# The last bias of a mixture-of-experts layer: added by VectorE instead of by a one-row matmul

**Profile.** The page is one execution under the profiler, slowest core; times in us unless marked ns, Lnnn a source line. Parts: engine busy times, 40 slices in busy tenths (PEclk is TensorE's granted clock), DMA queues, the critical chain, the costliest instruction groups (busy, mean ns, idle before and its releaser), DMA issues. The chain is left out here.

```text
span 2149.4 us, 36258 instructions
## 1 busy us (share of the span) xinstructions
PE 1770.1 (82%) x10514; PEld 834.1 (39%) x10516; DVE 1424.7 (66%) x2478; ACT 1111.6 (52%) x2246; POOL 382.2 (18%) x439
## 2 busy tenths in 40 slices
PE   3977899999999859648974499999999999847990
PEld 2962133333332349526962022222222222134990
DVE  5446766666663154454667989999999999254664
ACT  1533155555556525312531078888888888822450
POOL 1224000000000012326464200000000000005555
PEclk9987599999999969769987599999999999978995
DMA  5115500111100011133752111011011010001662
GB/s 189 33 33 180 137 17 16 29 30 30 30 15 1 23 30 35 35 131 105 202 166 71 19 29 25 18 26 27 18 25 27 18 25 18 1 1 40 186 192 72
DMA packets 119004, 123.75 MB, mean 58 GB/s; under 512 B 16321, under 2 KB 103617, under 8 KB 118162
## 3 DMA queue, kind: packets, MB, share of 16 engines
q1 hardware_dynamic: 105874, 92.41, 15.2%
q0 software_dynamic: 13056, 30.43, 5.1%
HBM read 76.45 MB, written 46.33 MB: 57 GB/s over the span
## 5 line engine op out<-in xcount | busy, mean ns | idle before, releaser
L511 ACT ACTIVATE a2s_probs<-a2s_ps_s 128x512 f32<-128x512 f32 x1024 | 534.8, 602 | 169.1 <-PE a2s_ps_s L421 168.0
L544 DVE TENSOR_REDUCE a2s_half_max<-a2s_ps_m 128x1 f32<-128x1024 f32 x512 | 596.6, 1217 | 33.6 <-PE a2s_ps_m L397 29.3
L511 ACT ACTIVATE a1s_probs<-a1s_ps_s 128x512 f32<-128x512 f32 x512 | 273.8, 600 | 259.6 <-PE a1s_ps_s L421 258.9
L544 DVE TENSOR_REDUCE a1s_half_max<-a1s_ps_m 128x1 f32<-128x1024 f32 x256 | 301.2, 1218 | 138.7 <-PE a1s_ps_m L397 138.7
L421 PE MATMUL a2s_ps_s<-a2s_sq,a2s_sk 64*128 64x512 f16 x1024 | 297.9, 386 | 19.9 <-ACT a2s_probs L511 18.2
L435 PE MATMUL a2s_ps_o<-a2s_probs,a2s_vh 128*32 128x512 f32 x2048 | 274.5, 608 | 0.8 <-ACT a2s_probs L511 0.7
L397 PE MATMUL a2s_ps_m<-a2s_mk,a2s_mq 64*128 64x512 f16 x1024 | 211.2, 401 | 57.1 <-DVE a2s_half_max L544 35.1
L435 PE MATMUL a1s_ps_o<-a1s_probs,a1s_vh 128*64 128x512 f32 x1024 | 248.8, 607 | 1.0 <-ACT a1s_probs L511 0.7
L421 PEld LDWEIGHTS a2s_ps_s<-a2s_sq,a2s_sk 64*128 64x128 f16 x1024 | 74.8, 93 | 321.3 <-ACT a2s_probs L511 290.7
L397 PE MATMUL a1s_ps_m<-a1s_mk,a1s_mq 96*128 96x512 f16 x512 | 171.6, 420 | 16.2 <-DMA a1s_mk<-parts_k 8.0
L421 PE MATMUL a1s_ps_s<-a1s_sq,a1s_sk 98*128 98x512 f16 x512 | 174.8, 386 | 9.0 <-ACT a1s_probs L511 9.0
(11 more groups left out here) (474 smaller groups left out, 2308.6 us busy)
## 6 DMA issues: line engine op xcount, KB each, us to landing
x_by_slot<-a1s_blank POOLq DMA_DIRECT2D x16, 512.0 KB, 12.5
m3g_x_in<-x_by_slot SPq DMA_DIRECT2D x32, 256.0 KB
y_by_expert<-m3e_y SPq DMA_DIRECT2D x32, 256.0 KB, 2.5
m4g_x_in<-x_by_slot SPq DMA_DIRECT2D x32, 256.0 KB, 3.1
y_by_expert<-m4e_y SPq DMA_DIRECT2D x32, 256.0 KB, 2.5
all_experts<-in_L_experts SPq DMA_DIRECT2D x1, 6144.0 KB, 17.5
all_experts<-in_L_w SPq DMA_DIRECT2D x1, 4104.0 KB
a2s_mq<-parts_q SPq DMA_DIRECT2D x128, 32.0 KB
```

Of the source, the lines that this page charges most:

```text
L511: act.activation(probs[:, q % SLOTS, :], ps_s[:, q % SBANKS, :], ACT.Exp, scale=scale).then_inc(exp_done, 1)
L544: dve.reduce_max(half_max[:, of, c // 2, c % 2:c % 2 + 1], ps_m[:, slot, :], AX.X).then_inc(m_used, 1)
```

**Timings so far.**

| | before |
|---|---|
| time, median of 3 runs | 2155.72 us |
| time of the profiled execution | 2151.15 us |
| its span | 2149.4 us |
| its mean granted TensorE clock | 0.907 |
| TensorE busy, of the span | 1770.1 us (82%) |
| VectorE busy | 1424.7 us (66%) |
| ScalarE busy | 1111.6 us (52%) |
| bias matmuls, L1836, in each of the two phases | 48 records, 11.6 us |
| product matmuls of the third layer, L1839, in each | 96 records, 17.1 us |

**Reference program.**

```python
def _L0_ffn_ref(hidden_states, Wr, br, W1, b1, W2, b2, W3, b3):
    x = hidden_states.reshape(-1, d)
    router_logits = x @ Wr + br
    expert_mask = jax.nn.one_hot(jnp.argmax(router_logits, axis=-1), num_experts, dtype=x.dtype)
    out = jnp.zeros_like(x)
    for e in range(num_experts):
        h = jax.nn.gelu(x @ W1[e] + b1[e], approximate=False)
        h = jax.nn.gelu(h @ W2[e] + b2[e], approximate=False)
        y = h @ W3[e] + b3[e]
        out = out + expert_mask[:, e:e + 1] * y
    return out.reshape(b, s, d)
...
x = x + 0.5 * _L0_ffn_ref(_layernorm(x, axis=-1), ...)
x = x + _L0_attn_ref(_layernorm(x, axis=-1), ...)
x = x + 0.5 * _L0_ffn_ref(_layernorm(x, axis=-1), ...)
```

**Change tried.** The bias of the third layer is no longer brought into PSUM by a matmul of a row of ones with the bias row. The bias of all experts is kept on all 128 partitions, VectorE copies the expert's [128, 128] part beside the weights, and adds it while it takes the result out of PSUM. The row of ones and its semaphore go; two waits come in.

```diff
-        b3 = [sc.sb(f"b3{i}", [1, D]) for i in range(2)]
+        b3 = [sc.sb(f"b3{i}", [P, D]) for i in range(2)]
...
-        ones = sc.sb("ones", [1, P])
...
             def third(t, par):
                 pe.wait_ge(w3_staged, t + 1)
                 pe.wait_ge(y_copied, t + 1)
-                pe.matmul(ps_y[:, par, 0:D], ones[:, :], b3[par][:, :], start=True, stop=False)
                 for f in range(F2):
                     pe.wait_ge(g2_done, t * F2 + (2 * F2 + f + 1))
                     last = pe.matmul(ps_y[:, par, 0:D], h2[par][:, f, :], w3[par][:, f, :],
-                                     start=False, stop=(f == F2 - 1))
+                                     start=(f == 0), stop=(f == F2 - 1))
...
-            pe.wait_ge(ones_set, 1)
...
-            dve.memset(ones[:, :], 1.0).then_inc(ones_set, 1)
...
             def stage3(t, par, e):
                 dve.wait_ge(y_done, t + 1)
+                dve.wait_ge(y_copied, t + 1)
                 dve.tensor_copy(b3[par][:, :], w["b3"][:, bass.ds(e * D, D)])
...
-                dve.tensor_copy(y[par][:, :], ps_y[:, par, 0:D]).then_inc(y_copied, 1)
+                dve.wait_ge(w3_staged, t + 1)
+                dve.tensor_tensor(y[par][:, :], ps_y[:, par, 0:D], b3[par][:, :], ALU.add).then_inc(y_copied, 1)
...
-              "w3": experts[:, w3_at:], "b3": sc.sb("b3", [1, L0_MOE.E * D]),
+              "w3": experts[:, w3_at:], "b3": sc.sb("b3", [P, L0_MOE.E * D]),
...
-                           ("L0_experts", w0["w3"], a["L0_w3"]), ("L0_experts", w0["b3"][:, :], a["L0_b3"])))
+                           ("L0_experts", w0["w3"], a["L0_w3"]), ("L0_experts", w0["b3"][:, :], a["L0_b3"].partition_broadcast(P))))
```

More of the change, by code:

```diff
@@ L1767, in gelu_experts_phase @@
         stored = [sc.sem(f"stored{i}") for i in range(2)]
-        ones_set = sc.sem("ones_set")
         t_done, h1_done, h2_done, y_done = (sc.sem(n) for n in ("t_done", "h1_done", "h2_done", "y_done"))
@@ L2176, in lay_out @@
     a["L0_w3"] = f(i["L0_ffn_W3"].reshape(8, 2, P, D).transpose(2, 0, 1, 3).reshape(P, -1))
-    a["L0_b3"] = f(i["L0_ffn_b3"].reshape(1, -1))
+    a["L0_b3"] = f(i["L0_ffn_b3"].reshape(-1))
     a["L0_wq"] = f(i["L0_attn_Wq"].T)
```

**Estimate beforehand.** The prediction took TensorE's stream to set the period in the two expert stages. Its terms summed to 2155.7 - 19.7 + 1.2 = 2137.2 us; predicted 2137 us, 8 times in 10 between 2131 and 2146 us.

**Outcome.** New time over old: 0.9872, so faster.

The kernel after took 2126.54 us (median of 4 runs, 2122.92 to 2129.08), against 2154.06 us (median of 4, 2150.77 to 2156.7) for the kernel before, measured beside it: a ratio of 0.9872, 95% interval 0.9847 to 0.9896, or 27.5 us less. The two profiled spans differ by 2149.4 - 2121.2 = 28.2 us, at the same mean granted clock of 0.907.

A forecast was written before the change was run, and what follows sets the result against it.

The forecast's parts named there:

- Which engine bounds: Two expert stages of the first layer: TensorE, busy 15.00 of 15.00 us, sets the period, 3.84 us a tile before.
- about 2 of 3.43 us a tile: Expert stages after the change: VectorE works about 2 us of a tile's predicted period of 3.43 us, off the path.
- removed: 0.41 us a tile: TensorE's weight-load queue in both expert stages: dropping the bias pass saves 0.41 us a tile, 48 x 0.41 = 19.7 us.
- The terms added on the other side: Costs added to the path by the start-up bias load and at the ends of the expert stages: 1.2 us in all.
- a gap that would remain: Weight-load queue: a load after the 128-row product might keep part of the 0.41 us as a gap, giving smaller gains.
- the longer load: Start-up load of the bias, 4 KB to 512 KB ahead of the normalised rows: at most 5 us later, estimated 1 us on the path.
- the ends of the stages: End of each expert stage: VectorE's added work reaches the path by some 0.1 us.
- The addition with a second operand: VectorE's taking of the result in the expert stages: an estimated 0.05 us more than the 0.29 us copy.
- The rival through the granted clock: Denser work ahead of attention lowers the mean clock from 0.907 to 0.895, costing 29 us: 2165 us; slower by over 0.2%: 0.03.

**Why the prediction was wrong.**

**The main cause of the measured time: the one-row bias matmul cost TensorE 0.60 us a tile, of which only 0.22 us was the pass itself; the rest was two gaps of 0.2 us in the queue of weight loads, one at the step from 128-row weights to one-row weights and one at the step back.** 48 tiles x 0.60 us = 28.8 us, beside 28.2 us between the profiled spans and 27.5 us between the medians. The runs that show it: with the bias pass kept but made 128 rows high the kernel took 2134.57 us and a tile 3.46 us, against 3.24 us without the pass and 3.84 us with the one-row pass. Two one-row passes in a row took 4.07 us a tile, and the same two set apart by the product 4.46 us, as there are then four such steps and not two.

**Which engine bounds: right.** The prediction held that TensorE's stream sets the period of a tile. After the change its loads fill all of the 15.00 us of a window and each tile is shorter by what left that stream. VectorE, put at about 2 of 3.43 us a tile, works 1.8 to 1.9 of 3.24 us.

**The step that failed: the size of "removed: 0.41 us a tile".** The prediction read the pass from the start of its first load to the start of the product's first load (105.75 - 105.33 = 0.42 us, and 0.41 a tile earlier). That counts the gap behind the one-row loads and misses the one ahead of them, which sits between the end of the last full load, at 103.35 + 1.86 = 105.21 us, and 105.33 us. Full loads start before the previous one has ended: after the change the next load starts 0.08 us before that end. So 0.12 + 0.08 = 0.20 us a tile was left out. With 0.60 in place of 0.41 us the term is 48 x 0.19 = 9.1 us larger, and the forecast falls from 2137.2 to 2128.1 us, below the lower bound of 2131 us. That is most of the 10.7 us between forecast and measurement. The terms added on the other side account for 1.2 us, and the median of the kernel before, with one run more beside the kernel after, is 2154.06 us where the forecast started from 2155.7; against that, the measured gain of 27.5 us is 1.3 us short of 28.8 us. The prediction also took for granted that the rest of the period would stay as it was, and looked for a surprise only in the other direction, a gap that would remain. The trace before had the hint: the weight loads were busy 14.15 us of a window in which TensorE's matmuls were busy all 15.00 us, and from 63 to 143 us their queue idled 2.7 us ahead of the bias loads of 22 tiles and 2.5 us ahead of the product's of 21, 0.12 us a tile at each place.

**The terms on the other side: too large.** The prediction put 1.2 us on the path for the longer load and the ends of the stages. The normalised rows did land 1.2 us later (11.1 against 9.9 us), but nothing was waiting for them then: the next phase began at 34.62 against 34.64 us, and the first gather that reads them at 45.83 against 45.84 us. With the bias matmul kept at a height of 64 rows, so with its gaps, but with the longer load and VectorE's larger copy, the kernel took 2152.1 us beside 2152.75 us for the kernel before. The addition with a second operand was estimated 0.05 us dearer than the copy; both take a median of 292 ns.

**The rival through the granted clock: did not happen.** The prediction feared that denser work would lower its mean to 0.895 and bring the time to 2165 us. The mean is 0.907 in both profiled runs and 0.902 to 0.907 over the four runs of the kernel after, and it is 1.00 in the windows of the expert phase.

**Why a step in height costs: open.** Passes of 1 and 64 rows have the gaps, passes of 96 and 128 rows do not (with 64 rows 3.85 us a tile and 2152.1 us in all, with 96 rows 3.46 us and 2134.67 us). At such a step the matmul starts together with its own weight load (105.34 and 105.33 us), where between full loads the load runs 0.11 us ahead, beside the matmul before it. The Trainium skill, in "TensorEngine Tiling (Array Packing)", section "Key Properties", says that a change of the array's tiling mode drains the engine, and its section "Available Configurations" lists row divisions of 128, 64 and 32 rows. That agrees with the runs here, if a matmul of 64 rows or fewer is run in a divided mode and one of 96 rows in the whole array; the records show heights and not modes, so the gaps and the heights that have them are shown, and the mode as their reason is argued and not shown.

**What to carry to other kernels.**

In a dense stream of full-height matmuls, a flat one (the usual row of ones for a bias) can cost more than its two loads: here 0.60 us for 0.22 us of work, in float32 at a granted clock of 1.00. If it can't go to another engine that has time, making it full height by spreading the row and dividing the ones gave back 0.38 of the 0.60 us here, and 96 rows did as well as 128. Two flat passes cost less side by side (4.07 us a tile) than apart (4.46 us). Read what an instruction costs from the first start of the group before it to the start of the group behind it, and take off what the group before it lasts, start to start, in front of an ordinary successor: the gap ahead of the instruction belongs to it as much as the one behind.

**What the hardware showed that was not expected.**

- A step between 128-row weights and weights of 1 or 64 rows cost 0.2 us in each direction, at a granted clock of 1.00; between 128 and 96 rows it cost nothing (the starts of the 96-row pass of two loads and of the product behind it are 0.23 us apart, as with 128 rows).
- One-row loads follow each other without the gap (0.22 us for a one-row pass behind another one-row pass).
- VectorE's addition from PSUM with a second operand from SBUF took the time of the plain copy from PSUM, 292 ns for 128x128 float32.
